# A four-layer graph kernel: constant loads, the work ahead of the first item, two changes of layer and the last item rearranged

## The diff under test

- The two 64 x 64 weights are loaded by SyncE right behind `x[0]`, each `a` by one DMA on ScalarE's queue; the adjacency waits for them and then goes out on SyncE. `x[2]` and `x[3:8]` are separate loads, behind the adjacency.
- In the prologue ScalarE makes four of the eight `maskT` parts (before: two) and copies `par_rows`; VectorE makes the eight natural mask parts earlier in its list; `miss` and `C` alternate; `base` is made on GpSimd.
- `betas` is copied from `par_rows` on GpSimd, instead of loaded by a DMA that repeats 64 values for each of 128 x 8 rows.
- The addition of eps ahead of each power moves from VectorE to GpSimd.
- At MEAN to CHAN and in CHAN, ScalarE, TensorE and VectorE have another order; at CHAN to ATT3, `rden`/`att` of CHAN come ahead of `shift`, and TensorE's broadcast one row tile earlier.
- The last item is finished and stored in three parts (row tiles 0 to 3, 4 to 5, 6 to 7).

```diff
@@ sync
             sync.dma_start(xs[:, 0:1], xv[:, 0:1]).then_inc(S["x_in0"], 16)
+            for g, name in enumerate(("L0_gnn_W", "L3_gnn_W")):
+                sync.dma_start(wnat[g][:], w_in[name]).then_inc(S["w_in"], 16)
...
+            sync.wait_ge(S["w_in"], W_IN)
+            for t in range(0, T, 2):
+                sync.dma_start(adj[:, t:t + 2], av[:, t:t + 2]).then_inc(S[f"adj_in{t // 2}"], 16)
...
-            sync.dma_start(xs[:, 2:B], xv[:, 2:B]).then_inc(S["x_in2"], 16)
+            sync.wait_ge(S[f"adj_in{T // 2 - 1}"], 16)
+            sync.dma_start(xs[:, 2:3], xv[:, 2:3]).then_inc(S["x_in2"], 16)
...
                 spread_s1((ATT0, b))
-                if b == 2:
-                    sync.dma_start(betas[:], w_in["L1_gnn_ln_beta"].rearrange("(o t d) -> o t d", o=1, t=1).to_broadcast([P, T, D]))\
-                        .then_inc(S["betas_in"], 16)
+                if b == 0:
+                    sync.dma_start(xs[:, 3:B], xv[:, 3:B]).then_inc(S["x_in3"], 16)
@@ gpsimd
+                pool.wait_ge(S["ln_ss"], item(*a))
+                g.tensor_scalar(vare[:], var[:], EPS, None, ALU.add).then_inc(S["ln_var"], 1)
                 pool.wait_ge(S["ln_var"], item(*a))
                 g.tensor_tensor(rstd[:], vare[:], mhalf[:], ALU.pow).then_inc(S["ln_rstd"], 1)
...
+            pool.wait_ge(S["rows_sb"], 1)
+            pool.wait_ge(S["deg1_sb"], 1)
+            g.tensor_tensor(base[:], along(par_row(B_NEIGH)), spread(some[:], D), ALU.mult).then_inc(S["base_sb"], 1)
+            pool.wait_ge(S["base_sb"], 1)
+            g.tensor_tensor(base[:], base[:], along(par_row(B_SELF)), ALU.add).then_inc(S["base2_sb"], 1)
+            g.tensor_copy(betas[:], along(par_row(BETA))).then_inc(S["betas_sb"], 1)
@@ vector: last item
+            def last_part(f, par, k):
+                ts = LAST[k]
+                cs = slice(ts.start // 2, ts.stop // 2)
+                dve.wait_ge(S["scaled_done"], CH * (att_item(*f) - 1) + cs.stop)
...
+                v.tensor_tensor(x[:, f[1], ts], dx[:, par, ts], x[:, f[1], ts], ALU.add).then_inc(S["xlast_done"], 1)
@@ vector: step, b in ATT3 and f in CHAN
                     fill(f, other)
+                    rden_F(f, other)
+                    att_F(f, other)
                     shift_B(b, other)
...
                     var_A(z)
-                    rden_F(f, other)
-                    att_F(f, other)
                     diff_half(m, half, 0)
@@ vector: step, b in CHAN and f in MEAN
                     diff_F(f, other)
-                    if m[0] == CHAN:
-                        scale_E(e, half)
-                        rden_F(f, other)
-                        att_F(f, other)
+                    scale_E(e, half)
                     diag_B(b)
-                    if m[0] == MEAN:
-                        scale_E(e, half)
+                    rden_F(f, other)
+                    att_F(f, other)
                     shift_B(b, other)
                     hm_B(b, f, other)
-                    if m[0] == MEAN:
-                        rden_F(f, other)
-                        att_F(f, other)
@@ vector: prologue
-            for k in range(PAIRS):
-                miss_B((0, 0), 0, k)
-            for k in range(PAIRS):
-                cmp_B((0, 0), 0, k)
+            masks((0, 0), 0, 0)
+            masks((0, 0), 0, 1)
+            sum_A((0, 2))
...
@@ scalar: step
+                if m and m[0] == CHAN and f and f[0] == MEAN:
+                    evac_M(m, half, 0)
+                    sq_F(f)
+                    evac_M(m, half, 1)
+                    ee_B(b, other)
+                    soft_h_A(a, half)
+                    soft_A(a, half)
...
@@ scalar: prologue
             s1_A((0, 0), 0)
+            maskT_part(1)
+            maskT_part(3)
+            maskT_part(5)
+            maskT_part(7)
...
@@ tensor: mxt_B
-                last = nc.tensor.transpose(mx[:, 0:P], smx[:], ident[:])
-                if b[0] == CHAN:
+                    pe.wait_ge(S["feat_done"], b[1] + 1)
                     for t in range(T):
-                        last = mm(mx[:, MEANS:MEANS + D], ones[:], feat[:, par, t], start=(t == 0), stop=(t == T - 1))
-                last.then_inc(S["mxt_done"], 1)
+                        mm(mx[:, MEANS:MEANS + D], ones[:], feat[:, par, t], start=(t == 0), stop=(t == T - 1))
+                pe.wait_ge(S["smx_done"], avg_item(*b))
+                nc.tensor.transpose(mx[:, 0:P], smx[:], ident[:]).then_inc(S["mxt_done"], 1)
@@ tensor: step, m in ATT
                     main_M(m, half, 0)
+                    if f and f[0] == CHAN:
+                        mbc_B(b, other)
                     main_M(m, half, 1)
-                    mbc_B(b, other)
+                    if not f or f[0] != CHAN:
+                        mbc_B(b, other)
```

More of the change, by code:

```diff
@@ L170, in build @@
             conv_done conv_relu_done osum_done ocent_done osq_done oss_done ovar_done orstd_done
[L171 removed]
+            onorm_done ogamma_done betas_sb xbeta_done elu_done x_done last_sum last_den last_fill last_rden last_dx xlast_done out_done x_in3""".split() + [f"adj_in{k}" for k in range(T // 2)]
         S = {n: sem(n) for n in names}
@@ L259, in store @@
                     sync.wait_ge(S["x_done"], 16 * item(ATT3, b))
-                else:
-                    sync.wait_ge(S["xlast_done"], 1)
-                sync.dma_start(ov[:, b:b + 1], xs[:, b:b + 1]).then_inc(S["out_done"], 16)
+                    sync.dma_start(ov[:, b:b + 1], xs[:, b:b + 1]).then_inc(S["out_done"], 16)
+                    return
+                for k, ts in enumerate(LAST):
+                    ds = slice(ts.start * D, ts.stop * D)
+                    sync.wait_ge(S["xlast_done"], k + 1)
+                    sync.dma_start(ov[:, b, ds], xs[:, b, ds]).then_inc(S["out_done"], 16)
             for b in range(B):
                 spread_s1((ATT0, b))
-                if b == 2:
-                    sync.dma_start(betas[:], w_in["L1_gnn_ln_beta"].rearrange("(o t d) -> o t d", o=1, t=1).to_broadcast([P, T, D]))\
-                        .then_inc(S["betas_in"], 16)
+                if b == 0:
+                    sync.dma_start(xs[:, 3:B], xv[:, 3:B]).then_inc(S["x_in3"], 16)
             for b in range(B):
@@ L361, in sum_A @@
                 if l == 0:
-                    dve.wait_ge(S[f"x_in{b}" if isinstance(b, int) and b < 2 else "x_in2"], 16)
+                    dve.wait_ge(S[f"x_in{min(b, 3)}"], 16)
                 else:
@@ L379, in var_A @@
                 dve.wait_ge(S["ln_sq"], item(*a))
+                if item(*a) > 1:
+                    dve.wait_ge(S["ln_var"], item(*a) - 1)
                 v.tensor_reduce(var[:], sq[:], AX_X, ALU.add).then_inc(S["ln_ss"], 1)
-                dve.wait_ge(S["ln_ss"], item(*a))
-                v.tensor_scalar(vare[:], var[:], EPS, None, ALU.add).then_inc(S["ln_var"], 1)
             def h_A(a, par):
@@ L600, in elu_F @@
                         .then_inc(S["elu_done"], 1)
[L602 to L606, removed]
+            def last_part(f, par, k):
+                ts = LAST[k]
+                cs = slice(ts.start // 2, ts.stop // 2)
+                dve.wait_ge(S["scaled_done"], CH * (att_item(*f) - 1) + cs.stop)
+                plus = acc[:, cs, 0:2 * VQ].rearrange("p c (t v) -> p c t v", v=VQ)[:, :, :, 0:V]
+                both = num[:, par, ts].rearrange("p (c t) v -> p c t v", t=2)
+                v.tensor_tensor(both[:, :, :, 0:V], plus, both[:, :, :, V:VQ], ALU.add).then_inc(S["last_sum"], 1)
+                dve.wait_ge(S["last_sum"], k + 1)
+                v.tensor_tensor(den[:, ts], num[:, par, ts, D], lone[:, ts], ALU.add).then_inc(S["last_den"], 1)
+                n = ts.stop - ts.start
+                v.copy_predicated(num[:, par, ts, 0:D], spread(lone[:, ts].bitcast(I32), D),
+                                  hm[:, par].unsqueeze(1).to_broadcast([P, n, D])).then_inc(S["last_fill"], 1)
+                dve.wait_ge(S["last_den"], k + 1)
+                v.reciprocal(rden[:, ts, 0], den[:, ts]).then_inc(S["last_rden"], 1)
+                dve.wait_ge(S["last_fill"], k + 1)
+                dve.wait_ge(S["last_rden"], k + 1)
+                if k == 0:
+                    dve.wait_ge(S["x_done"], 16 * (item(*f) - 2))
+                v.scalar_tensor_tensor(out=dx[:, par, ts], in0=num[:, par, ts, 0:D], scalar=0.0,
+                                       in1=spread(rden[:, ts, 0], D), op0=ALU.max, op1=ALU.mult).then_inc(S["last_dx"], 1)
+                dve.wait_ge(S["last_dx"], k + 1)
+                v.tensor_tensor(x[:, f[1], ts], dx[:, par, ts], x[:, f[1], ts], ALU.add).then_inc(S["xlast_done"], 1)
             def masks(b, par, k):
@@ L614, in step @@
                 from_chan = f and f[0] == CHAN
+                if f and last_of_all(f):
+                    last_part(f, other, 1)
+                    last_part(f, other, 2)
+                    return
                 if b and b[0] in ATT and not from_chan:
@@ L720, in step @@
```

(132 more changed lines are left out.)

53 lines of the change are left out of this document (26 added, 27 removed).

## The program it belongs to

```python
h = maximum(layernorm(x), 0)        # ahead of each of the four layers
# layer 0 (ATT0) and layer 3 (ATT3): attention over neighbours
hw = h @ W                          # layer 3: W transposed
e = leaky_relu(hw @ a1 [i] + hw @ a2 [j], slope 0.2)
x = x + elu(softmax(where(adj > 0, e, -9e15)) @ hw)     # layer 3: relu instead of elu
# layer 1 (MEAN): mean over neighbours
n = where(deg > 0, (A @ h) / maximum(deg, 1) @ W_neigh + b_neigh, 0)
o = relu(h @ W_self + b_self + n)
x = x + layernorm(o) * gamma + beta
# layer 2 (CHAN): a softmax over neighbours for each feature
feat = softplus(h * w0 / sqrt(2) + b0)
score = feat * wa + ba
x = x + einsum('bijd,bjd->bid', softmax(where(adj > 0, score, -1e9), axis=j), feat)
```

## Where the time went without the edit

| | |
|---|---|
| profiled execution: its time, its span | 524.62 us, 522.7 us |
| busy: TensorE, VectorE, ScalarE, GpSimd | 434.6, 441.8, 324.4, 109.0 us |
| 28 to 42 us: VectorE and ScalarE busy, of 14 us | 13.95, 9.56 us |
| `maskT` copies from PSUM, one: VectorE (6 of them), ScalarE (2) | 1.22, 1.01 us |
| first normalised `h` of item (0,0) begins | 12.55 us |
| four `miss` operations ahead of the first `C`, in a row | 38.16 us to 40.65 us |
| distance between like pieces of the chain of waits in ATT0, MEAN, CHAN | 16.0, 9.6, 14.3 us |
| load of `betas`: issued, time to landing | 56.13 us, 15.6 us |
| small packets of it while they run, bandwidth | about 20 GB/s |
| last evacuation by ScalarE begins; last addition to `x`; last store is issued | 516.91, 519.59, 520.31 us |
| `rden` reciprocal of 128 x 512 in CHAN | 3.34 us |

### Profiler output for the unedited kernel

The page is one execution under the profiler, slowest core; times in us unless marked ns, Lnnn a source line. Parts: engine busy times, 40 slices in busy tenths (PEclk is TensorE's granted clock), DMA queues, the critical chain, the costliest instruction groups (busy, mean ns, idle before and its releaser), DMA issues.

```text
span 522.7 us, 21751 instructions
## 1 busy us (share of the span) xinstructions
PE 434.6 (83%) x9888; PEld 417.3 (80%) x9888; DVE 441.8 (85%) x831; ACT 324.4 (62%) x731; POOL 109.0 (21%) x95
## 2 busy tenths in 40 slices
PE   0739849999999998889487999999859789988995
PEld 0638848889889988788487999999849688988995
DVE  3699957999999568989869999998788899989782
ACT  1284738897887365466656666664566478777761
POOL 2201102110122236555213222211110111012000
PEclk9977979999999999999698999999967899999999
DMA  6701102212132222431111110011220122224222
GB/s 245 285 14 31 53 12 64 64 44 64 23 85 43 44 43 45 74 53 24 21 21 21 22 22 17 8 21 23 62 62 34 32 64 66 50 55 103 86 46 59
DMA packets 12923, 28.81 MB, mean 55 GB/s; under 512 B 3104, under 2 KB 3232, under 8 KB 12320
## 3 DMA queue, kind: packets, MB, share of 16 engines
q0 software_dynamic: 5616, 10.23, 11.5%
q1 hardware_dynamic: 6160, 12.98, 7.4%
q10 hardware_dynamic: 1056, 4.23, 2.1%
HBM read 15.04 MB, written 2.16 MB: 33 GB/s over the span
## 4 chain that ended last, share of the span: by engine, by line
PE 29%; DVE 24%; issue 21%; ACT 11%; DMA 4%; POOL 4%; ACTq 0%; POOLq 0%; DVEq 0%
PE acc L1118 7%; PE acc L1110 6%; PE acc L1113 6%; PE pj L1041 4%; ACT below L879 3%; DVE hits L466 2%; DVE rest L504 2%; DVE hits L458 2%; PE small L1065 2%; DMA s1bc<-s_rows 2%; POOL rstd L302 2%; DVE var L380 2%; DVE low L511 2%; PE tp L1025 2%; DVE smb L401 1%
## 5 line engine op out<-in xcount | busy, mean ns | idle before, releaser
L1110 PE MATMUL acc<-top,hits 128*128 128x65 bf16 x1024 | 193.9, 196 | 26.0 <-DVE hits L466 22.3
L1110 PE MATMUL acc<-rest,hits 128*128 128x65 bf16 x1024 | 193.8, 197 | 0.0
L1113 PE MATMUL acc<-low,hits 128*128 128x65 bf16 x1024 | 193.6, 195 | 0.0
L1113 PE MATMUL acc<-rest,hits 128*128 128x65 bf16 x1024 | 193.6, 196 | 0.0
L1113 PE MATMUL acc<-top,hits 128*128 128x65 bf16 x1024 | 193.5, 195 | 0.0
L1110 PE MATMUL acc<-low,hits 128*128 128x65 bf16 x1024 | 193.5, 195 | 0.0
L879 ACT ACTIVATE below<-s1bc,hp 128x1024 int8<-128x1024 f32 x128 | 142.5, 1140 | 10.0 <-issue 6.1
L1118 PE MATMUL acc<-rest,maskT 128*128 128x64 bf16 (+1 forms) x1024 | 139.8, 208 | 0.0
L1118 PE MATMUL acc<-low,maskT 128*128 128x64 bf16 (+1 forms) x1024 | 139.7, 206 | 0.0
L1110 PEld LDWEIGHTS acc<-top,hits 128*128 128x128 fp8e4 x1024 | 100.9, 99 | 31.2 <-DVE hits L466 25.6
L302 POOL TENSOR_TENSOR rstd<-vare,mhalf 128x8 f32<-128x8 f32 x32 | 59.2, 1851 | 311.4 <-DVE vare L382 311.3
(11 more groups left out here) (138 smaller groups left out, 981.0 us busy)
## 6 DMA issues: line engine op xcount, KB each, us to landing
s1bc<-s_rows SPq DMA_DIRECT2D x16, 512.0 KB, 3.7
x<-dx POOLq DMA_DIRECT2D x31, 256.0 KB, 3.7
hits<-in_adj ACTq DMA_DIRECT2D x4, 1024.0 KB, 8.7
x<-betas POOLq DMA_DIRECT2D x8, 256.0 KB, 3.4
out_x<-x SPq DMA_DIRECT2D x8, 256.0 KB, 4.2
x<-in_x SPq DMA_DIRECT2D x1, 1536.0 KB, 14.6
x<-in_x SPq DMA_DIRECT2D x2, 256.0 KB, 2.9
s_rows<-s1row SPq DMA_DIRECT2D x16, 4.0 KB
```

The costliest lines, as they stand in the source:

```text
L1110: mm(acc[:, c, o:o + V], C[:, par, j, rowt], cuts[s_][:, j, 0:V], start=(j == 0 and s_ == 0), stop=False)
L1113: last = mm(acc[:, c, o + V:o + VQ], miss[:, par, j, rowt], cuts[s_][:, j, V:VQ], start=False, stop=(j == T - 1 and s_ == 2))
```

## On the chip

Run time went down by 4.9%.

| | before | after |
|---|---|---|
| median | 524.82 us | 499.6 us |
| lowest to highest | 522.87 to 526.49 us | 498.3 to 510.93 us |
| profiled execution: its time, its span | 524.62, 522.7 us | 498.3, 496.4 us |
| busy: TensorE, VectorE, ScalarE, GpSimd | 434.6, 441.8, 324.4, 109.0 us | 431.9, 434.3, 327.1, 130.9 us |

The kernel before was run once more for this comparison, so its median is not the 525.95 us of the start. The run of 510.93 us was a slow one, at a granted clock of 0.943 against 0.951 to 0.952 in the others, and the ratio leaves it out. The ratio after to before is 0.9508, with a 95% interval from 0.9465 to 0.9551: 4.9% faster. TensorE executes 9,888 products in both and is busy for 431.9 instead of 434.6 us; what shrank is mainly its waits.

What follows compares the result with a forecast made beforehand. Inside the layers TensorE or VectorE was taken as nearly full, so gains lie where TensorE pauses: 525.95 - 7 - 6 - 3.5 - 4.5 - 1.5 + 1 = 504.5 us. Predicted 504 us, 80% between 496 and 512.

Steps and rivals of the forecast that it cites:

- The prologue: Up to the first main product (41.88 us): copies leave VectorE, weights come sooner, ScalarE becomes the limit; 7 us off.
- The pause: First layer, mid-projection: TensorE's 6.9 us stall, read as an instruction fetch behind the betas load's small packets; 6 us off.
- MEAN to CHAN: At this change of layer, ScalarE's exponentials come ahead of the softplus, shortening one of TensorE's two waits; 3.5 us off.
- CHAN to ATT3: At this change of layer VectorE is the limit; the 3.34 us reciprocal fills its idle time; 4.5 us off.
- GpSimd's longer path to rstd: Two eps additions on GpSimd lengthen each item's path by a few tenths, perhaps exposed in MEAN alone; 1 us on.
- The tail: Between last evacuation and last store, 3.4 us of VectorE work on the whole item shrinks to a quarter; 1.5 us off.

## Review

### Why the prediction came out right, and where its terms were off

The forecast was 504 us, between 496 and 512 us, and 499.6 us was measured: in the range, 4.4 us below the middle. The main cause of the gain is that TensorE's long waits outside the steady stretches were removed, above all at two places. One was a pause of 6.9 us in the third item of the first layer: while `betas` was loaded in 1,024 rows of 256 bytes, no 16 KB packet of the instruction queue arrived for 13 us, and TensorE stood in the middle of a projection. With `betas` copied on the chip and nothing else changed the step there fell from 24.1 to 16.1 us and the kernel from 523.77 to 517.83 us. The other was where CHAN hands over to ATT3, where VectorE's 3.34 us reciprocal stood in front of what TensorE waited for: with the order there put back alone the kernel took 505.95 us, and the four steps 68.7 instead of 63.6 us. (A step is the time between the starts of VectorE's `low` operation in successive items.) Together the two places gave 8.15 and 8.10 us of the 26.3 us by which the profiled span fell.

**The prologue: 7 us were forecast, 3.5 us came. This is the step that failed.** It took the start of the first main product as the measure and ScalarE's list as the limit. That start moved by 7.6 us, but a product goes only as far as the mask pairs let it, and the last of its four pairs came 4.0 us earlier. The masks need the signs, and the signs need one row that is written to DRAM and spread to all partitions. That row was ready 4.1 us earlier, but it was sent out only behind the wait for the whole adjacency and landed at 24.9 us, so that the signs started 0.4 us earlier than before. With the row sent from ScalarE's queue and the large load of the last five graphs moved far behind it, the row landed 2.6 us earlier, 2.1 of them by the earlier issue, and the signs and all items up to the end of MEAN were 1.9 us earlier. With the row on that queue but the large load issued at the same moment, it landed 1.2 us later than in the kernel after: both the moment of issue and the traffic beside it count. Then `base` on GpSimd, which the sum didn't price, cost 0.95 us: with it back on VectorE the next item was that much earlier. If the two add up, which no run tried, 0.6 us of the miss are left open.

**The pause: 6 us were forecast, 8.15 us came in the trace.** The forecast read it as an instruction fetch behind the small packets. The runs bear that out as far as the packets go: the same 256 KB in rows of 2 KB landed in 4.0 instead of 15.6 us, the pause was gone, and the kernel took 514.98 us against 523.77 us. That the packets carry TensorE's instructions is inferred. The size was off because the step lost more than the pause: from 73.6 to 76 us, right behind it, TensorE's granted clock was 0.5, the lower of its two levels, and from 64 to 84 us it averages 0.83; with `betas` copied on the chip it is 1.00 in the same stretch. In whole runs the removal alone gave 5.9 us (4.0 to 7.8 us by the interval); why that is under the step's 7.9 us is not settled.

**MEAN to CHAN: 3.5 us were forecast, 1.5 us came.** The exponentials did move ahead of the softplus, and VectorE's wait for them fell from 2.82 to 1.52 us, no further. The wait for TensorE's broadcast in front of the shift, 1.17 us, is gone as well, but that for TensorE's transposition rose from 0.33 to 1.06 us. Together that is 1.74 us less idle time of VectorE, and the step in which it lies fell by 1.83 us, from 18.40 to 16.57 us; the step ahead of it grew by 0.54 us. This is read from the trace; no run isolated it.

**CHAN to ATT3: 4.5 us were forecast, 8.1 us came.** The limit was named rightly, VectorE's list, and also what fills its idle time. The term was too small because it counted VectorE's idle time alone. TensorE lost more behind the two reciprocals: 5.7 us until VectorE had made the third mask pair, and 2.6 us, again under the name "issue", until VectorE had read the PSUM banks that the next product overwrites. In the kernel after the longest wait for a mask pair there is 1.8 us, and the other wait is gone. Putting the old order back brought both waits back (5.6 and 3.3 us) and cost 5.1 us in these four steps. Of the remaining 3.0 us, 1.9 are the last CHAN item's step, from 17.32 to 15.42 us, where VectorE no longer idles 1.98 us for ScalarE; 1.1 us are not located.

**CHAN itself: nothing was forecast, 2.5 us came.** Its step fell from 14.26 to 13.63 us. The forecast took VectorE as nearly full; it had 0.35 us of idle time per item in front of `shift`, waiting for TensorE's broadcast, and the eps addition was in its list. From the start of `var` to that of `feat` it now takes 0.60 instead of 0.79 us, from `dx` to `shift` 0.60 instead of 1.03 us: together 0.62 us. This, too, is read from the trace alone.

**GpSimd's longer path to rstd: 1 us of loss was forecast.** MEAN's step rose from 9.59 to 9.70 us, which makes 0.44 us in the layer. That fits in direction; that it is the eps addition (265 ns in the median on GpSimd) and not the order was argued, not tried.

**The tail: 1.5 us of gain were forecast, 1.75 us came.** The last part works on a quarter of the item: its addition to `x` takes 0.29 us where that of the whole took 0.69 us.

The missed terms pulled both ways: 5.5 us too much for the prologue and MEAN to CHAN, 8.3 us too little for the pause, CHAN and CHAN to ATT3. That the total came within 4.4 us of the middle is in part luck.

### What to carry to other kernels

Where the profile shows a pause of TensorE without a semaphore, first look in the program for a wait at that place: one such pause here was a wait for PSUM banks. Where there is none, look at the instruction queue's packets beside the loads in flight. A constant repeated into hundreds of short rows was cheaper here made on the chip from one row: a copy of 0.6 us in place of a load of 15.6 us. In a chain of in-order engines, an early start of the first product is no measure: find the last piece that it needs, and what lands last in front of that. At a change of layer, put the longest operation that nobody waits for into the place where its engine waits anyway, and not in front of an operation that another engine waits for.

### What the runs showed of the hardware that was not expected

- A load of 256 KB in 256-byte rows, all read from the same 256 bytes of DRAM, took 15.6 us and moved about 20 GB/s for most of that; in 2 KB rows it took 4.0 us. The Trainium skill, DMA: Bandwidth & Descriptors, section "Why small descriptors are slow (HBM only)", puts a cost of 27% on a 256-byte descriptor for a fixed overhead per packet. The measured factor of 3.9 has the same direction and is far larger; the measurement decides. That the source is one single place may have a part in it, which wasn't tried.
- While that load ran, from 58 to 71 us, no 16 KB packet of the instruction queue arrived, and TensorE stood from 66.7 to 73.6 us in a place where its program has no wait. With the load in long rows or without it, two such packets arrived in the same stretch and the pause was gone.
- VectorE and GpSimd take turns. VectorE's `h`, 0.69 us elsewhere, took 1.52 us: GpSimd's first operation on `base` ended at 42.76 us, and `h` at 43.31 us. GpSimd's second took 1.59 instead of 1.04 us, ending 1.1 us behind `h`. With only a copy of 0.61 us left on GpSimd, `h` took 1.07 us, ending 0.54 us behind it. By the Trainium skill, SBUF — State Buffer, section "SBUF: two separate sides", such a pair shares a port by an exclusive lock, so the later one waits for the whole of the other. These rows agree: in both runs `h` ends some 0.55 us behind the end of GpSimd's operation.
- The kernel after ran at a granted clock of 1.00 from 58 to 66 us, and the same program up to there, with only the order at ATT3 put back, at 0.57 in that stretch: 121 matrix products instead of 207 in 8 us of a busy TensorE, and 2.7 us more over two steps. What set it off isn't known, so a step of one execution is compared with that of another only with the granted clock of both beside it.
